# A rotated projection is written by ScalarE once, and its halves change places in the sine products

### Which function is being tuned?

```python
def _apply_rope(x, cos, sin):
    x1, x2 = (x[..., :d2], x[..., d2:])
    return concatenate([x1 * c - x2 * s, x2 * c + x1 * s], axis=-1)
q = (h @ wq + bq).reshape(B, L, H, HD) * scale
k = (h_or_y @ wk + bk).reshape(B, L, H, HD)
q, k = _apply_rope(q, cos, sin), _apply_rope(k, cos, sin)
# then softmax(q k^T) v, wo, residual, norm
```

### What does the change do?

ScalarE writes the projection with its bias to `val`, one instruction for all 128 partitions. The rotating engine multiplies it by the cosines into `rot[:, 0]`, then makes the sine products one half at a time, reading one half of `val` and writing the other half of `rot[:, 1]`, and subtracts. The sine table is the same; the half read is now also the half of the table, hence the subtraction. GpSimd waits for its own preceding product before each half; VectorE doesn't. The rest of the diff lets ScalarE or VectorE be chosen for some copies; every entry of its tables names the engine that had the work before, and `ORDER` stays.

```diff
-        ROTATION = 3
+        ROTATION = 4
+        HALVES = ((P // 2, 0), (0, P // 2))
...
                 eng.wait_ge(tab_in, 16)
-                eng.wait_ge(e_done, E_AT[at] + 1)
-                for term in range(2):
-                    eng.tensor_tensor(rot[:, term, 0:cols], rot[:, term, 0:cols], tab[:, cos + term, 0:cols], ALU.mult)\
-                        .then_inc(rotated, 1)
-                eng.wait_ge(rotated, done + 2)
-                eng.tensor_tensor(val[:, 0:cols], rot[:, 0, 0:cols], rot[:, 1, 0:cols], ALU.add).then_inc(rotated, 1)
+                eng.wait_ge(*unit_copied[E_AT[at]])
+                eng.tensor_tensor(rot[:, 0, 0:cols], val[:, 0:cols], tab[:, cos, 0:cols], ALU.mult).then_inc(rotated, 1)
+                for half, (to, of) in enumerate(HALVES):
+                    if turner(n) == "pool":
+                        eng.wait_ge(rotated, done + 1 + half)
+                    eng.tensor_tensor(rot[to:to + P // 2, 1, 0:cols], val[of:of + P // 2, 0:cols],
+                                      tab[of:of + P // 2, cos + 1, 0:cols], ALU.mult).then_inc(rotated, 1)
+                eng.wait_ge(rotated, done + 3)
+                eng.tensor_tensor(val[:, 0:cols], rot[:, 0, 0:cols], rot[:, 1, 0:cols], ALU.subtract).then_inc(rotated, 1)
...
                 if kind in ("q", "k", "kc"):
...
-                    for term, to, of, rows_ in ((0, 0, 0, P), (1, 0, P // 2, P // 2), (1, P // 2, 0, P // 2)):
-                        ins = act.activation(rot[to:to + rows_, term, 0:cols], src[of:of + rows_, 0:cols], ACT.Identity,
-                                             bias=vec[of:of + rows_, column:column + 1], scale=1.0)
-                    ins.then_inc(e_done, 1)
+                    act.activation(val[:, 0:cols], src[:, 0:cols], ACT.Identity, bias=vec[:, column:column + 1],
+                                   scale=1.0).then_inc(e_done["act"], 1)
```

More of the change, by code:

```diff
@@ L175, in weigher, with normaliser, copier @@
     return WEIGHS[n][k]
+POSTS = ("dve", "dve", "dve", "dve")
+HATS = ("act", "act", "act", "act", "act", "act", "act", "act", "act", "act", "act", "act")
+def normaliser(kind, n):
+    return POSTS[n] if kind == "post_norm" else HATS[n]
+COPIES = {
+    "keep": ("act", "act", "act", "act", "act", "act", "act", "act", "act", "act", "act", "act"),
+    "turn_max": ("act", "act", "act", "act", "act", "act", "act", "act", "act", "act", "act", "act"),
+    "turn_out": ("act", "act", "act", "act", "act", "act", "act", "act", "act", "act", "act", "act"),
+    "turn_hat": ("act", "act", "act", "act", "act", "act", "act", "act", "act", "act", "act", "act"),
+}
+def copier(kind, n):
+    return COPIES[kind][n] if kind in COPIES else "act"
 def turner(n):
@@ L325, in build @@
         v_full, v_out = sem("v_full"), sem("v_out")
-        e_full, e_done = sem("e_full"), sem("e_done")
+        e_full, e_done = sem("e_full"), {"act": sem("e_done_act"), "dve": sem("e_done_dve")}
         e_weighted = {"pool": sem("e_weighted_pool"), "dve": sem("e_weighted_dve")}
@@ L330, in build @@
         pv_done = sem("pv_done")
-        o_copied = sem("o_copied")
+        o_copied = {"act": sem("o_copied_act"), "dve": sem("o_copied_dve")}
         dve_done = sem("dve_done")
@@ L337, in build, with normed_by @@
         var_ready, rstd_ready = sems(B, "var_ready"), sems(B, "rstd_ready")
-        hat_ready = sem("hat_ready")
+        normed = {"act": sem("normed_act"), "dve": sem("normed_dve")}
         y_stored = sem("y_stored")
+        unit_copied, keep_copied, counted = [], [], {"act": 0, "dve": 0}
+        for kind, n, _ in ORDER:
+            for _ in range(E_UNITS.get(kind, 0)):
+                counted[copier(kind, n)] += 1
+                unit_copied.append((e_done[copier(kind, n)], counted[copier(kind, n)]))
+        counted = {"act": 0, "dve": 0}
+        for kind, n, _ in ORDER:
+            if kind == "keep":
+                counted[copier(kind, n)] += 1
+                keep_copied.append((o_copied[copier(kind, n)], counted[copier(kind, n)]))
+        def normed_by(engine, at):
+            kinds = ("post_norm", "hat") if engine == "act" else ("hat",)
+            return sum(kind in kinds and normaliser(kind, n) == engine for kind, n, _ in ORDER[:at + 1])
         def splits_before(at):
@@ L354, in rotations, with result_ready @@
             return sum(kind in ("q", "k", "kc") for kind, *_ in ORDER[:at + 1])
-        ROTATION = 3
+        def result_ready(eng, n, k):
+            if k == 0 and n >= RING and (n - RING) // B == CROSS:
+                eng.wait_ge(v_full, V_AT[PLACE[("fc2", n - RING, 0)]] + 1)
+            eng.wait_ge(pv_done, pv_at(n, len(STEPS[n // B]) // 2 * (k + 1)))
+        ROTATION = 4
+        HALVES = ((P // 2, 0), (0, P // 2))
         def turn_and_split(eng, at, kind, n, k):
@@ L457, in _ @@
                 if kind == "turn_max":
-                    sp.wait_ge(e_done, E_AT[at] + 1)
+                    sp.wait_ge(*unit_copied[E_AT[at]])
                     sp.dma_start(q_st[n % Q_RING][M_ROW:M_ROW + PARTS], m_tr[n % RING][:]).then_inc(m_stacked[n % RING], 16)
@@ L528, in _ @@
                     step, u = divmod(k, 2)
-                    pool.wait_ge(e_done, E_AT[at] + 1)
+                    pool.wait_ge(*unit_copied[E_AT[at]])
                     both = e[0:SK, pv_at(n, step) % 2, 2 * u:2 * u + 2, :]
@@ L540, in _ @@
                 if kind == "stats":
-                    inverse_deviation(b, a + 1 + k if a == LAYER0 else a + 2, a != LAYER0 or k == 1)
+                    following = "post_norm" if a == LAYER0 and k == 0 else "hat"
+                    inverse_deviation(b, a + 1 + k if a == LAYER0 else a + 2, normaliser(following, n) == "act")
                 if kind == "hat":
@@ L562, in _ @@
                 a, b = n // B, n % B
-                if kind in E_UNITS and kind != "fc1":
+                mine = copier(kind, n) == "act"
+                if kind in E_UNITS and kind != "fc1" and mine:
                     act.wait_ge(e_full, E_AT[at] + 1)
@@ L568, in _ @@
                         act.wait_ge(done, count)
-                    act.activation(val[:], src, ACT.Identity, bias=vec[:, V_BQ0:V_BQ0 + 1], scale=1.0).then_inc(e_done, 1)
+                    act.activation(val[:], src, ACT.Identity, bias=vec[:, V_BQ0:V_BQ0 + 1], scale=1.0).then_inc(e_done["act"], 1)
                 if kind in ("q", "k", "kc"):
@@ L593, in _ @@
                         elif kind == "q_parts":
-                            act.wait_ge(e_done, E_AT[PLACE[("q0", n, 0)]] + 1)
+                            act.wait_ge(*unit_copied[E_AT[PLACE[("q0", n, 0)]]])
                         else:
@@ L602, in _ @@
                             fill_next()
-                if kind == "turn_max":
-                    act.activation(m_tr[n % RING][:], ps_e16[0:PARTS * H, E_AT[at] % E_RING, 0, 0:S], ACT.Copy).then_inc(e_done, 1)
+                if kind == "turn_max" and mine:
+                    act.activation(m_tr[n % RING][:], ps_e16[0:PARTS * H, E_AT[at] % E_RING, 0, 0:S], ACT.Copy).then_inc(e_done["act"], 1)
                 if kind == "exp":
@@ L615, in _ @@
                     act.activation(e[0:keys, place % 2, 2 * u:2 * u + 2, 0:cols], ps_e[0:keys, E_AT[at] % E_RING, :, 0:cols],
[L616 to L625, removed]
+                                   ACT.Exp).then_inc(e_done["act"], 1)
+                if kind == "keep" and mine:
+                    result_ready(act, n, k)
+                    act.activation(o_un[n % RING][:, k, :], ps_o[:, :], ACT.Copy).then_inc(o_copied["act"], 1)
+                if kind == "turn_out" and mine:
+                    act.activation(o_tr[b][:], src, ACT.Copy).then_inc(e_done["act"], 1)
+                if kind in ("post_norm", "hat") and normaliser(kind, n) == "act":
+                    act.wait_ge(rstd_ready[b], 1 if kind == "post_norm" else a + 2)
                     for t in range(T):
@@ L628, in _ @@
                                              bias=offset[b][:, t:t + 1], scale=rstd[b][:, t:t + 1])
-                    ins.then_inc(hat_ready, 1)
-                if kind == "turn_hat":
+                    ins.then_inc(normed["act"], 1)
+                if kind == "turn_hat" and mine:
                     g, bias = LN_GB[a]
                     act.activation(h_tr[b][:], src, ACT.Identity, bias=vec[:, bias:bias + 1], scale=vec[:, g:g + 1])\
-                        .then_inc(e_done, 1)
+                        .then_inc(e_done["act"], 1)
                 if kind == "fc1":
@@ L642, in _ @@
                         if c % 2:
-                            ins.then_inc(e_done, 1)
+                            ins.then_inc(e_done["act"], 1)
         @block.vector
@@ L701, in _ @@
                     src = ps_v[:, unit % V_RING, :]
+                mine = copier(kind, n) == "dve"
+                if kind in E_UNITS and mine:
+                    dve.wait_ge(e_full, E_AT[at] + 1)
+                    turned = ps_e[:, E_AT[at] % E_RING, 0, :]
```

(38 more changed lines are left out.)

### Where does the old version spend its time?

The page is one execution under the profiler, slowest core; times in us unless marked ns, Lnnn a source line. Parts: engine busy times, 40 slices in busy tenths (PEclk is TensorE's granted clock), DMA queues, the critical chain, the costliest instruction groups (busy, mean ns, idle before and its releaser), DMA issues.

```text
span 445.9 us, 7831 instructions
## 1 busy us (share of the span) xinstructions
PE 364.5 (82%) x2864; PEld 189.7 (43%) x2864; DVE 283.4 (64%) x651; ACT 287.6 (65%) x427; POOL 202.6 (45%) x259
## 2 busy tenths in 40 slices
PE   4077988587777879998999979998889789988776
PEld 2044444152333444543445524554435345533554
DVE  3175888999789989972598428875246670730320
ACT  6882654564653446688857746668988888586452
POOL 8212645723869837482755343527531270110220
PEclk9996999898999989999999989999999999996999
DMA  6364522032021202101310121201202121000001
GB/s 196 110 203 122 191 97 73 7 106 91 27 92 50 72 4 71 39 2 47 123 49 2 47 65 44 70 17 46 68 16 90 40 82 42 29 4 1 24 1 48
DMA packets 36738, 27.97 MB, mean 63 GB/s; under 512 B 12495, under 2 KB 35727, under 8 KB 36444
## 3 DMA queue, kind: packets, MB, share of 16 engines
q1 hardware_dynamic: 36700, 27.47, 20.7%
HBM read 5.53 MB, written 1.05 MB: 15 GB/s over the span
## 4 chain that ended last, share of the span: by engine, by line
PE 40%; ACT 21%; DVE 17%; POOL 7%; issue 6%; DMA 5%; SPq 3%; ACTq 0%; DVEq 0%; POOLq 0%
PE ps_o L916 10%; ACT e L615 8%; PE ps_v L855 7%; PE ps_e L881 6%; DVE negm L742 5%; DVE e L715 4%; ACT rot L578 4%; SPq L429 3%; DMA q_flat<-m_tr 3%; PE ps_v L949 3%; PE ps_e L890 2%; PE ps_v L930 2%; PE ps_e L941 2%; PE ps_v L861 2%; ACT hat L627 2%
## 5 line engine op out<-in xcount | busy, mean ns | idle before, releaser
L615 ACT ACTIVATE e<-ps_e 77x1024 f32<-77x1024 f32 (+2 forms) x192 | 147.6, 805 | 67.6 <-PE ps_e L881 25.7
L742 DVE TENSOR_REDUCE negm<-ps_v 128x6 f32<-128x462 f32 (+5 forms) x272 | 154.6, 615 | 50.5 <-PE ps_v L855 27.3
L916 PE MATMUL ps_o<-e,v_st 128*32 128x512 f32 (+3 forms) x768 | 84.5, 513 | 5.8 <-DVE e L715 3.3
L855 PE MATMUL ps_v<-k_flat,q_flat 125*128 125x512 bf16 (+3 forms) x256 | 60.8, 309 | 10.3 <-DVE negm L742 5.9
L538 POOL TENSOR_SCALAR_AFFINE_SELECT e<-e 128x256 f32<-128x256 f32 x96 | 38.9, 413 | 46.8 <-ACT e L615 45.8
L881 PE MATMUL ps_e<-q_flat,k_flat 128*128 128x512 bf16 (+3 forms) x256 | 54.5, 302 | 4.7 <-ACT e L615 1.7
L505 POOL TENSOR_TENSOR rstd<-var,minus_half 128x4 f32<-128x4 f32 x16 | 19.2, 1200 | 69.9 <-DVE var L677 69.5
L531 POOL TENSOR_TENSOR e<-e,weight_t 77x1024 f32<-77x1024 f32 x15 | 37.3, 2494 | 27.5 <-ACT e L615 27.5
L368 POOL TENSOR_TENSOR rot<-rot,tab 128x512 f32<-128x512 f32 (+1 forms) x24 | 26.5, 1124 | 40.0 <-ACT rot L578 40.0
L861 PE MATMUL ps_v<-causal,ident 128*128 128x128 bf16 (+2 forms) x176 | 43.9, 250 | 0.0
L855 PEld LDWEIGHTS ps_v<-k_flat,q_flat 125*128 125x128 bf16 x256 | 22.8, 100 | 43.3 <-DVE negm L742 24.5
(11 more groups left out here) (117 smaller groups left out, 536.1 us busy)
## 6 DMA issues: line engine op xcount, KB each, us to landing
q_flat<-q SPq DMA_DIRECT2D x108, 128.0 KB
k_flat<-k SPq DMA_DIRECT2D x36, 128.0 KB
kc_flat<-kc SPq DMA_DIRECT2D x72, 19.2 KB
w<-in_weights SPq DMA_DIRECT2D x1, 1088.0 KB, 5.2
h_tr<-in_x_t SPq DMA_DIRECT2D x4, 256.0 KB, 3.2
resb<-in_x SPq DMA_DIRECT2D x4, 256.0 KB, 5.1
tab<-in_rope SPq DMA_DIRECT2D x1, 1024.0 KB, 7.8
out<-res SPq DMA_DIRECT2D x4, 256.0 KB, 2.3
```

What stands on the lines that cost most here:

```text
L615: act.activation(e[0:keys, place % 2, 2 * u:2 * u + 2, 0:cols], ps_e[0:keys, E_AT[at] % E_RING, :, 0:cols], ACT.Exp).then_inc(e_done, 1)
L742: dve.tensor_reduce(negm[n % RING][:, t, h:h + heads], src[:, 0:heads * keys].rearrange("p (h k) -> p h k", h=heads), AX_X, ALU.max, negat ...
L855: ins = pe.matmul(dst[:, m * keys:(m + 1) * keys], queries[0:M_ROW, h + m, t * P:(t + 1) * P], rhs, start=(m == 0 and a != LAYER0), stop=( ...
L916: ins = pe.matmul(ps_o[32 * j:32 * j + 32, S - cols:S], v_st[n % RING][:, at_v:at_v + 32], e[:, place % 2, j, 0:cols], start=first, stop=l ...
```

### How long did it take before?

| | |
|---|---|
| median of 3 runs | 448.67 us (448.66 to 449.08) |
| profiled execution | 447.64 us, span 445.9 us |
| TensorE matmul busy | 364.5 us (82%) |
| ScalarE busy | 287.6 us (65%) |
| VectorE busy | 283.4 us (64%) |
| GpSimd busy | 202.6 us (45%) |
| chain that ended last | PE 40%, ACT 21%, DVE 17%, POOL 7% |

### Faster or slower?

Run time went up by 0.51%.

The new kernel takes 450.35 us (median of 16 runs) beside 448.73 us of the kernel before in the same runs; the ratio is 1.0051, with a 95% interval from 1.0028 to 1.0074. The prediction was 445.2 us, with 441.0 to 449.5 as its range. Ratios here leave disturbed runs out, so they need not equal the quotient of the medians to the last digit.

A forecast was written before the change was run, and what follows sets the result against it. No single engine was taken to bound the kernel; ScalarE's projection writes held about 4% of the chain, some 17 of 445.9 us. Gains summed to 6 or 7 us, about half arriving: 445.2 us, between 441.0 and 449.5.

The forecast's parts named there:

- half a product costs a whole one: Rotation's sine products: one on 64 partitions was taken to last as long as one on 128, 1.27 us on GpSimd.
- The counts of work: All rotations: 19 us of ScalarE's writes removed; added products of 12.5 us on GpSimd, about 2.3 us on VectorE.
- where the chain goes on through TensorE or ScalarE's next exponential: After ScalarE's writes, TensorE waiting for the PSUM buffer or the exponential: whole 1.4 us saved, four or five places, about 6 us.
- The halving from 6 or 7 to 3.5 us: Whole kernel: with queue orders unchanged and neighbouring chains close, about half the summed gain was expected to arrive, 3.5 us.
- where it goes through VectorE 0.7 us is gained: Rotations on VectorE: 1.4 us of writes saved less a 0.7 us product, leaving 0.7 us, once or twice.
- where it goes through GpSimd nothing is left: Rotations on GpSimd: the 1.4 us saved is given back as a 1.27 us product and two short waits.
- The slower end: GpSimd's third product regularly stretched by 1 us, delaying mask cuts and splits in most of nine rotations: near 452 us.

### Why was the prediction wrong?

The main cause of the loss is the third product of each rotation, above all GpSimd's: with one write and two products on both engines the kernel took 446.59 us (0.9951 of the kernel before), with GpSimd's third product added 449.16 us (1.0013), with VectorE's added instead 447.20 us (0.9962), with both, which is the new kernel, 450.35 us (1.0051). The saved writes gave 0.49%, the third product took 1.0%. (An engine with two products behind one write leaves out the exchange of the halves.) How the 1.0% divides is known only roughly: VectorE's third product is worth 0.11% alone and 0.38% on top of GpSimd's, both within the intervals.

- **That half a product costs a whole one** held: 1.264 us for 64 partitions beside 1.270 us for 128 on GpSimd. The counts of work held too: ScalarE lost 19.2 us of busy time and GpSimd gained 13.1.
- **That where the chain goes on through TensorE or ScalarE's next exponential the whole 1.4 us goes, four or five times, about 6 us,** is the step that failed. The removed writes alone, with no product added, gave 2.3 us over all sixteen rotations. The chain before does go on that way at five rotations of 512 columns, but it doesn't show how close the next input came. In the new kernel TensorE's next product or ScalarE's next exponential came 0.16, 0.30, 0.18, 0.33 and 0.55 us sooner after the start of the write, 1.52 us in sum. At one TensorE still had other scores to make until nearly the end of the old writes (188.17 and 188.26 us); at three ScalarE came to wait for its next scores instead; at one the exponential came 1.50 us sooner, but TensorE then waited for work that GpSimd does behind the longer rotation. Even with two products GpSimd came to the inverse deviation behind its rotation at about 190 us only 0.44 us sooner, held by VectorE's variance. The halving from 6 or 7 to 3.5 us was meant for this, and was too mild even without the price of the product.
- **That where it goes through VectorE 0.7 us is gained** had the wrong sign at VectorE's first two rotations, of which the second is on the chain. At the first VectorE was still busy with earlier work of its queue when ScalarE ended its three writes, so the shorter write gave nothing and the added product cost its whole length: 2.15 us became 2.99 us. At the second it had waited only 0.28 us, and from the start of the write to the end of the rotation 4.19 us became 4.66 us. Where VectorE had long waited for the writes, at its third rotation, 4.28 us became 3.73 us, a gain of 0.55 us. Little of this reaches the end by itself: VectorE's third product alone moved the time by 0.11%.
- **That where it goes through GpSimd nothing is left** held where GpSimd waited for the write: from the write to the end of the rotation 6.06 us before and 6.15 us after, at the place shown below. It missed GpSimd's first rotation, where GpSimd had waited only 0.49 us for the writes and 6.60 us became 7.40 us. And it compared the new path only with the old one, while the gain foreseen through TensorE needed GpSimd's path to get shorter as well: both meet again behind the rotation, as at the exponential that came 1.50 us sooner and TensorE's product 0.16 us. I take this to be why GpSimd's product is worth 0.62% against a single write, though against three writes it looks paid for.
- **The slower end was foreseen by another way**: that GpSimd's third product would be stretched by 1 us in most rotations. In most it was not: two of GpSimd's eighteen half products of 512 columns took 2.13 us, the others 1.26 to 1.28, and before two of its eighteen products took 2.25 and 2.26 us. One closing subtraction took 2.13 us too, where none was stretched before. All three stand in GpSimd's first two rotations, and none is stretched in the trace with one write and two products; how much of the 1.0% is this and how much the plain length of the product stays open.

The chain of the new kernel at the place where GpSimd's path is the one that counts (start us, us, what):

```profile
228.53 0.70 ACT val L628
...
229.37 1.28 POOL rot L413
230.65 0.07 issue
230.72 1.27 POOL rot L417
232.00 0.07 issue
232.06 1.28 POOL rot L417
233.34 0.07 issue
233.41 1.27 POOL val L420
234.68 0.73 POOL e L587 x2
```

The path before was 2.08 us of writes and three operations of GpSimd; now it is one write and four, and behind them stand the mask cuts that TensorE waits for. What ScalarE gains shows best late in the traces, where its own queue is the one that counts: at the last rotation of 77 columns three writes of 0.97 us together became one of 0.31, and the new kernel's lag behind the old trace fell from 370.38 - 366.10 = 4.28 us to 370.58 - 367.10 = 3.48 us at the next exponential. Of the profiled pair's 2.5 us, 0.9 us stood ahead of the first rotation and is no part of the change; the ratio of the runs is the measure.

### What carries over to other kernels?

A line's share of the chain says who came last, not by how much: before a saving is booked, look up when the waiting engine ended its own previous work and when its second-latest input came, and book only the difference (0.16 to 0.55 us at five places here, not 1.4). Work that moves from a source engine to its consumer is free only where the consumer waits for it; where the consumer's queue is still busy, the source's time was already hidden and the added work counts in full. To price such a trade, run the saving without the added work, even if the kernel then leaves out a part of the result: 446.59 and 450.35 us told in one step what the chain hid.

### What did the runs show of the hardware?

GpSimd and VectorE hold each other up in both directions. In the new kernel GpSimd's first half product, which began at 124.90 while VectorE multiplied two SBUF inputs, took 2.13 us instead of 1.27; and at the rotation around 190 us VectorE's small addition to the variance took 0.69 us beside GpSimd's last step of the rotation, and 0.17 us in the kernel with one write and two products, where GpSimd was idle by then. VectorE's timeline, new kernel and then one write with two products:

```profile
195.77 0.69 DVE L724 TENSOR_SCALAR var<-mv 128x4 f32<-128x4 f32 x1
```

```profile
195.51 0.17 DVE L720 TENSOR_SCALAR var<-mv 128x4 f32<-128x4 f32 x1
```

The longer one ended at 196.46, GpSimd's step at 196.44: the ends fit a wait for that step. The Trainium skill, SBUF — State Buffer, section "Who interferes with whom", says that a VectorE instruction with two SBUF inputs contends with a GpSimd instruction that reads SBUF, that some VectorE forms with one input, tensor_scalar among them, can contend as well, and that the one that issues second waits for the end of the first. The trace agrees with it: the half product that began 0.28 us after VectorE's 1.28 us product, and so 1.00 us before its end, took 0.86 us longer, and the addition ended with GpSimd's step.
